# Column sums of the ternary weights moved behind state 3's fill, residual and biases moved to their place

**Profiler page.** One profiled execution on the slowest core, in us unless ns is written; L12 is line 12 of the kernel. 1 busy time (PEld: TensorE's weight loads), 2 busy tenths in 40 slices (PEclk: granted clock), 3 DMA queues, 4 the chain that ended last, 5 costly groups with the idle time before them and its releaser, 6 DMA issues.

```text
span 82.8 us, 1489 instructions; the slowest of 8 cores (81.6 to 82.8 us)
## 1 busy us (share of the span) xinstructions
PE 75.3 (91%) x520; PEld 64.3 (78%) x520; DVE 69.0 (83%) x117; ACT 61.0 (74%) x137; POOL 52.0 (63%) x44
## 2 busy tenths in 40 slices
PE   4979999988999789898999999999999999999750
PEld 4959854735688589797799989999989889898430
DVE  5089689788899889999999998998979552999960
ACT  2467897699999999999999999999903052363250
POOL 5405679905663999899999999899996000001500
PEclk9999999999999999999999999999999999999999
DMA  1997900000029999620000000000000000000003
GB/s 14 245 223 224 328 36 0 0 0 8 16 30 115 315 339 259 274 68 0 0 0 0 0 0 0 8 0 0 0 0 0 0 0 8 0 0 0 4 0 127
DMA packets 2631, 5.47 MB, mean 66 GB/s; under 512 B 432, under 2 KB 1344, under 8 KB 2496
## 3 DMA queue, kind: packets, MB, share of 16 engines
q1 hardware_dynamic: 2336, 4.98, 21.7%
q10 hardware_dynamic: 288, 0.39, 1.7%
HBM read 5.10 MB, written 0.28 MB: 65 GB/s over the span
## 4 chain that ended last, share of the span: by engine, by line
PE 69%; DVE 15%; issue 6%; DMA 4%; ACT 2%; DVEq 0%
PE psum L321 14%; PE psum L308 12%; PE psum L311 8%; DVE state L857 6%; PE psum L456 4%; PE psum L360 4%; DMA xin<-x 4%; PE psum L294 4%; PE psum L368 3%; PE psum L554 3%; PE psum L374 3%; PE psum L533 2%; PE psum L380 2%; PE psum L334 2%; DVE psum L839 2%
## 5 line engine op out<-in xcount | busy, mean ns | idle before, releaser
L1044 POOL TENSOR_TENSOR state<-state,c_rep 128x1024 f32<-128x1024 f32 (+1 forms) x17 | 34.8, 2061 | 2.2 <-DMA c_rep<-c_rows 1.4
L857 DVE TENSOR_TENSOR_SCAN state<-decay,psum 128x1024 f32<-128x1024 f32 (+1 forms) x13 | 25.3, 1949 | 1.0 <-PE psum L308 1.0
L631 ACT ACTIVATE decay<-dt,A_neg 128x254 f32<-128x254 f32 x48 | 20.2, 500 | 0.0
L308 PE MATMUL psum<-diag_b,dtuT 128*128 128x128 f32 x120 | 18.0, 279 | 0.8 <-DVE diag_b L902 0.4
L308 PEld LDWEIGHTS psum<-diag_b,dtuT 128*128 128x128 f32 x120 | 16.0, 191 | 2.2 <-DVE state L857 0.8
L321 PE MATMUL psum<-ident,state 128*128 128x128 f32 x120 | 15.6, 273 | 0.0
L321 PEld LDWEIGHTS psum<-ident,state 128*128 128x128 f32 x120 | 13.7, 141 | 1.3 <-issue 1.1
L311 PE MATMUL psum<-ident,scan_in 128*128 128x128 f32 x60 | 11.9, 274 | 0.6 <-DVE state L857 0.6
L572 ACT ACTIVATE scan_in<-dtuT,b_col 128x512 f32<-128x512 f32 x15 | 10.2, 715 | 0.0
L294 PE MATMUL psum<-ones 128*128 128x128 f32 x56 | 9.1, 322 | 1.0 <-DVE eps L750 1.0
L1052 POOL TENSOR_TENSOR x3b<-x,ffn_bias 128x256 f32<-128x256 f32 x2 | 1.5, 727 | 13.6 <-DVE x L957 13.6
(11 more groups left out here) (137 smaller groups left out, 119.6 us busy)
## 6 DMA issues: line engine op xcount, KB each, us to landing
c_rep<-c_rows SPq DMA_DIRECT2D x1, 1152.0 KB, 12.9
w_gate<-gate_w SPq DMA_DIRECT2D x1, 512.0 KB, 8.4
c_rep<-c_rows SPq DMA_DIRECT2D x1, 512.0 KB, 9.9
w_out<-out_proj_w SPq DMA_DIRECT2D x1, 512.0 KB, 13.7
w_x<-x_proj_w SPq DMA_DIRECT2D x1, 320.0 KB, 6.4
w_hid<-hid_w ACTq DMA_DIRECT2D x1, 256.0 KB, 4.4
w_hid<-hid_w SPq DMA_DIRECT2D x1, 256.0 KB, 4.6
w_dt<-dt_proj_w SPq DMA_DIRECT2D x1, 256.0 KB, 7.5
```

What stands on the lines that cost most here:

```text
L308: last = nc.tensor.matmul(to, dtuT[:, b, cols], diag_b[:, (made - 1) % DIAGS, :], start=True, stop=True)
L631: nc.scalar.activation(to, dt[:, m, :].rearrange("p (b t) -> p b t", b=NB)[:, :, 1:T], ACT.Exp, scale=A_neg[:, m, n:n + 1]).then_inc(decay ...
L857: nc.vector.tensor_tensor_scan(unit_states(k), by.rearrange("p c t -> p (c t)"), source, 0.0, ALU.mult, ALU.add).then_inc(scan_ok, 1)
L1044: nc.gpsimd.tensor_tensor(s, s, cs, ALU.mult).then_inc(prod_ok, 1)
```

**Timings so far.**

- time, median of 3 runs: 84.3 us (84.25 to 84.55)
- the profiled execution's own time: 84.57 us
- its span on the slowest core (of 81.6 to 82.8): 82.8 us
- TensorE busy: 75.3 us, 91%
- VectorE busy: 69.0 us, 83%
- ScalarE busy: 61.0 us, 74%
- GpSimd busy: 52.0 us, 63%
- chain that ended last: TensorE, VectorE, issue: 69%, 15%, 6%
- granted TensorE clock, 8 cores: 0.992 to 1.000

**Task.**

```python
# scan: state = state * exp(dt * A) + (dt * u) * B ;  y_t = sum over n of state * C
x = x + ((y + u * D) * silu(gate)) @ out_proj_w
x = x + wkv(w, u, layernorm(x), ctx)
scale = mean(abs(weight))
w_ste = weight + (clip(round(weight / (scale + EPS)), -1, 1) * scale - weight)
x = x + layernorm(x) @ w_ste.T + bias
```

**Modification.**

- The column sums of w_ste, two products with ones into bank 3, move from the tail to behind the fill of unit 8 (state 3). They wait for tern_ok 5 and b_ok.
- ScalarE writes the negative means to SBUF behind its inputs for unit 12; the first gate product of sequence 1, in the same bank behind unit 12's fill, waits for that. VectorE's centring reads the means from SBUF.
- In the tail, the residual of sequence 1 and the biases of sequence 0 take the place where the sums were; both stood behind the second pair of transposes before. The biases wait for a scan instead of z_ok. The product with w_cen waits for the centring instead of the residual.
- Both first parts of z are transposed into bank 0, and ScalarE copies them once both are there.

```diff
--- before.py
+++ after.py
@@ -43,6 +43,7 @@
 BY_BATCH = 4
 SUM_LAG = 5
 BOTH_BY_DIAGONAL = (5, 8)
+SUM_WEIGHTS_AFTER = 8
 
 
 def build_decoder(nc, x, ctxT, hid_w, gate_w, x_proj_w, dt_proj_w, out_proj_w, ffn_wT, ffn_b, vectors, out):
@@ -116,6 +117,7 @@
         w_ffn = sb("w_ffn", [P, CT, HID])
         w_ste = sb("w_ste", [P, CT, HID])
         w_cen = sb("w_cen", [P, CT, HID])
+        w_mean_neg = sb("w_mean_neg", [P, HID])
         ffn_bias = sb("ffn_bias", [P, HID])
         vec = sb("vec", [P, vectors.shape[1]])
         A_neg = sb("A_neg", [P, MT, NSTATE])
@@ -190,7 +192,7 @@
 
 
         psum = ctx.enter_context(nc.psum_tensor("psum", [P, 8, 512], F32))
-        z_bank = [7, 0, 4, 5]
+        z_bank = [0, 0, 4, 5]
         flat = psum[:, :, :].rearrange("p b c -> p (b c)")
 
         c_dram = nc.dram_tensor("c_rows", (NSTATE, TOK), F32, kind="Internal").ap()
@@ -218,7 +220,8 @@
         xnT_act = sem("xnT_act")
         products_ok, tap_sums = sem("products_ok"), sem("tap_sums")
         dtu_ok, dtu_tr, dtuT_ok = sem("dtu_ok"), sem("dtu_tr"), sem("dtuT_ok")
-        w_mean, w_cen_ok, key_tr, ratio_ok = sem("w_mean"), sem("w_cen_ok"), sem("key_tr"), sem("ratio_ok")
+        w_mean, w_mean_ok, w_cen_ok = sem("w_mean"), sem("w_mean_ok"), sem("w_cen_ok")
+        key_tr, ratio_ok = sem("key_tr"), sem("ratio_ok")
         gate_mm, gate_ok = sem("gate_mm"), sem("gate_ok")
         in_early, in_act, diag_act, diag_dve = sem("in_early"), sem("in_act"), sem("diag_act"), sem("diag_dve")
         decay_ok, ring_ok, scan_ok, prod_ok, sum_ok = (sem("decay_ok"), sem("ring_ok"), sem("scan_ok"), sem("prod_ok"),
@@ -325,7 +328,8 @@
             def z_transpose(j):
                 b, ms = gated_parts[j]
                 pe.wait_ge(zT_ok, 2 if j < 2 else j + 1)
-                pe.wait_ge(scan_ok, UNITS if j > 1 else LAST_OF_0 + 2)
+                if j > 1:
+                    pe.wait_ge(scan_ok, UNITS)
                 for m in ms:
                     last = nc.tensor.transpose(psum[:, z_bank[j], m * T:(m + 1) * T], zT[:, b, m * P:(m + 1) * P], ident[:, :])
                 last.then_inc(z_tr, 1)
@@ -438,14 +442,24 @@
                     nc.tensor.matmul(psum[:, b, m * P:(m + 1) * P], skipped[:, m, b * T:(b + 1) * T], ident[:, :],
                                      start=(m == 0), stop=True, is_transpose=True, skip_group_check=True)
 
+            def sum_weights():
+
+                pe.wait_ge(tern_ok, 5)
+                pe.wait_ge(b_ok, 1)
+                for c in range(CT):
+                    last = nc.tensor.matmul(psum[:, 3, 0:HID], ones[:, :], w_ste[:, c, :], start=(c == 0), stop=(c == CT - 1))
+                last.then_inc(w_mean, 1)
+
             summed = 0
             for k in range(RING_FROM, TAIL_FROM):
                 fill(k)
                 if k == RING_FROM + 1:
                     for b in reversed(range(NB)):
                         start_y(b)
+                if k == SUM_WEIGHTS_AFTER:
+                    sum_weights()
                 if k in GATE_AFTER:
-                    pe.wait_ge(b_ok, 1)
+                    pe.wait_ge(w_mean_ok, 1)
                     gate_chunk(1, GATE_AFTER.index(k))
                 while k > RING_FROM + 4 and summed <= k - SUM_LAG:
                     add_up(summed)
@@ -467,17 +481,9 @@
             def add_up_tail(k):
                 add_up(k, tail_sum[batches[k][0]])
 
-            def sum_weights():
-
-                pe.wait_ge(tern_ok, 5)
-                pe.wait_ge(gate_ok, 1)
-                for c in range(CT):
-                    last = nc.tensor.matmul(psum[:, 3, 0:HID], ones[:, :], w_ste[:, c, :], start=(c == 0), stop=(c == CT - 1))
-                last.then_inc(w_mean, 1)
-
             def set_biases(b):
 
-                pe.wait_ge(z_ok, 2)
+                pe.wait_ge(scan_ok, UNITS - 2)
                 for i in range(2 * CT):
                     nc.tensor.matmul(psum[:, 6 + b, i * T:(i + 1) * T], biasT[:, i // CT, i % CT * P:(i % CT + 1) * P], ident[:, :],
                                      start=(i == 0), stop=True, is_transpose=True, skip_group_check=True)
@@ -497,7 +503,8 @@
             add_up_tail(p0)
             residual(0)
             add_up_tail(l0)
-            sum_weights()
+            residual(1)
+            set_biases(0)
             z_transpose(0)
             z_transpose(1)
             add_up_tail(p1)
@@ -509,11 +516,8 @@
             out_product(3, 0)
             z_transpose(2)
             z_transpose(3)
-            pe.wait_ge(w_cen_ok, 1)
-            residual(1)
             for m in range(MT):
                 out_product(m, 1)
-            set_biases(0)
 
             def transposed_keys(b):
 
@@ -549,6 +553,8 @@
                 for c in range(CT):
                     last = nc.tensor.transpose(psum[:, 6 + b, c * P:(c + 1) * P], x3[:, b, c * P:(c + 1) * P], ident[:, :])
                 last.then_inc(x3_tr, 1)
+                if b == 0:
+                    pe.wait_ge(w_cen_ok, 1)
                 pe.wait_ge(x3T_ok, b + 1)
                 for c in range(CT):
                     last = nc.tensor.matmul(psum[:, 2 + b, 0:HID], x3T[:, c, b * T:(b + 1) * T], w_cen[:, c, :],
@@ -672,6 +678,9 @@
                 while by_act[ahead][0] <= needed:
                     scan_input(ahead)
                     ahead += 1
+                if k == SUM_WEIGHTS_AFTER + 3:
+                    act.wait_ge(w_mean, 1)
+                    nc.scalar.activation(w_mean_neg[:, :], psum[:, 3, 0:HID], ACT.Copy, scale=-1.0 / HID).then_inc(w_mean_ok, 1)
             for p in range(len(pairs)):
                 for m in range(MT):
                     tail_decays(p, m)
@@ -690,7 +699,7 @@
                 nc.scalar.activation(fade[:, c, 1:T], drop[:, c, 1:T], ACT.Exp, bias=w_min[:, c:c + 1]).then_inc(fade_ok, 1)
 
             for j, (b, ms) in enumerate(gated_parts):
-                act.wait_ge(z_tr, j + 1)
+                act.wait_ge(z_tr, max(j + 1, 2))
                 nc.scalar.activation(z[:, ms[0]:ms[-1] + 1, b * T:(b + 1) * T],
                                      psum[:, z_bank[j], ms[0] * T:(ms[-1] + 1) * T].rearrange("p (m t) -> p m t", t=T),
                                      ACT.Copy).then_inc(z_ok, 1)
@@ -913,10 +922,9 @@
                     nc.vector.tensor_tensor(s, s, cs, ALU.mult).then_inc(prod_dve, 1)
             def centre_weights():
 
-                dve.wait_ge(w_mean, 1)
-                means = psum[:, 3, 0:HID].rearrange("p (a o) -> p a o", a=1).broadcast_to((P, CT, HID))
-                nc.vector.scalar_tensor_tensor(w_cen[:, :, :], means, -1.0 / HID, w_ste[:, :, :],
-                                               ALU.mult, ALU.add).then_inc(w_cen_ok, 1)
+                dve.wait_ge(w_mean_ok, 1)
+                means = w_mean_neg[:, :].rearrange("p (a o) -> p a o", a=1).broadcast_to((P, CT, HID))
+                nc.vector.tensor_tensor(w_cen[:, :, :], w_ste[:, :, :], means, ALU.add).then_inc(w_cen_ok, 1)
 
             centre_weights()
             gated(2)
```

**Estimate beforehand.** TensorE was taken to bound the kernel without a gap from 38.13 to 69.9 us. A delay of 2.7 us less 0.87 us at the end gave +1.8 us, 84.3 to 86.1 us, range 85.2 to 87.0.

**After the run.** Run time went up by 4.7%.

| | before | after |
|---|---|---|
| time, median | 84.28 us (84.02 to 84.72, 6 runs) | 88.55 us (88.0 to 90.42, 6 runs) |
| ratio | | 1.0471 (95%: 1.0435 to 1.0507) |
| profiled execution: time, span | 84.57 us, 82.8 us | 88.21 us, 86.4 us |
| TensorE busy | 75.3 us, 91% | 77.3 us, 89% |
| VectorE busy, GpSimd busy | 69.0 us, 52.0 us | 68.8 us, 51.9 us |

What follows compares the result with a forecast made beforehand.

Steps and rivals of the forecast that it cites:

- TensorE would stand about 2.2 us for the weights and push back all scans behind it: Behind state 3's fill: TensorE waits about 2.2 us for GpSimd's addition, ending at 33.07, then spends 0.87 us on the sums.
- The whole delay up to the fill of state 7: State 7's fill, which waited for a scan until 38.13 us, was to start near 40.8: 2.7 us late.
- Nothing takes the delay back: From 38.13 to 69.9 us TensorE is the chain of waits without a gap, so the 2.7 us delay stays.
- A clock lowered by the standing would make it more: At TensorE's wait for the weights: a lowered clock would raise the +1.8 us sum; no size was given.
- The residual (0.43) and the biases (0.44) leave the stretch that ends the kernel and give 0.87 us in full: They leave 66.8 to 69.5 us, where TensorE sets the end, and replace the sums in the tail: 0.87 us gained.
- ScalarE's copy of the means and the centring from SBUF are off the path: ScalarE's extra copy and the centring from SBUF were claimed to be off the path, with no term in the sum.

**Why the prediction had the direction right and the size wrong.**

The change moved the column sums of the ternary weights from the tail to behind the fill of state 3, and the time went from 84.28 to 88.55 us. **The main cause is that TensorE stands there, for 2.50 us in the profile, until GpSimd has made the weights, and that on most cores its granted clock falls to about half (0.54 over 3.6 us).** The wait alone, put into the kernel before with nothing moved, lengthened the cores' spans by 2.0 us where the clock held and by 3.8 us where it fell. With the same sums two states later, where the weights are ready, the cores' median span is 81.9 us, that of the kernel before 82.0. (A core's span is the time from its first to its last instruction, some 2 us less than the time of the whole chip.)

- *TensorE would stand about 2.2 us for the weights and push back all scans behind it.* Right, and 2.50 us in the profile. The whole delay up to the fill of state 7 was put at 2.7 us, a little low. On the core whose clock held, the scans of states 3 and 6 are 10.21 us apart instead of 7.26: 2.95 us more. Of that, 2.04 us are the wait (9.30 us apart with the wait alone) and 0.91 us the sums.
- *Nothing takes the delay back, since in the kernel before the chain of waits is TensorE without a gap from the fill of state 7, at 38.13 us, to 69.9.* Right. From the fill of state 7 to the end it is 44.25 us instead of 44.67, and that difference is the tail's.
- *"A clock lowered by the standing would make it more".* This is the step that failed: it was named, and its price in the sum was zero. Two cores of the profile started state 3's scan at the same time and stood the same 2.28 us for the weights. On the one whose clock held the scans of states 3 and 6 are 10.21 us apart, on the other 11.85: 1.64 us for the clock. On the slowest core they are 12.08 us apart; 0.22 us of that is longer standing, and 1.65 us the clock. The other measure is the kernel in which products of ones fill most of the standing: no clock fell, the sums came no earlier, and its cores took 84.55 us against the changed kernel's 86.2 on the cores with the low clock: 1.65 us. The low clock hit 34 of the changed kernel's 48 cores and at least four in every execution, and as the time is that of the slowest core, every execution paid it.
- *The residual (0.43) and the biases (0.44) leave the stretch that ends the kernel and give 0.87 us in full.* This missed by half: 0.42 us. It lies behind the products of sequence 1, where the biases had stood (15.35 us from the products to the end instead of 15.74); up to the products nothing was gained (28.90 us from the fill of state 7 instead of 28.93). The residual of sequence 1 had run while ScalarE copied z, which the products behind it need anyway; without it TensorE waits for that copy. In two kernels with the sums behind state 5, one with the residual put back and one with it moved, the products start at 66.68 and 66.67 us, in spans of 82.0 us both. In the profile of before the sign was there: ScalarE's copies of z started at 66.61 us, the residual at 66.62, and the weight load of the products, at 67.04, had waited for the first copy.
- *ScalarE's copy of the means and the centring from SBUF are off the path.* Right: both are in the kernel with the sums behind state 5, which is not slower.

The sum with the measured terms is 2.95 us for the wait and the sums, 0.22 for the later weights of the slowest core, 1.65 for the clock, less 0.42: 4.4 us, by the profiled cores, where the medians differ by 4.27 us. That the two agree so well is partly luck: the two profiled executions differ by 3.64 us only, since state 3's scan, ahead of all that was changed, started 0.80 us earlier in the one after (30.11 us instead of 30.91). The prediction's sum was 2.7 - 0.87 = 1.8 us. The range's upper end, 87.0 us, held the time that the kernel would have had without the fall of the clock (86.85 us in the one execution, of the kernel with products of ones in the standing, whose whole time can be compared).

**What to carry to other kernels.**

Before moving work of an in-order engine ahead, find when its operands are ready in the trace, and compare that with when the engine reaches the new place: here 0.87 us of work, moved to a place 2.3 to 2.5 us too early, cost 4 us, and two states later it cost nothing, but gained nothing either. When TensorE gains a gap like this one in a full stretch, price the clock as a term of its own, and price it at the slowest core. A pass that leaves the critical stretch gives its time only if what follows was not waiting for another engine in its shadow.

**What the runs showed of the hardware.**

- The clock fell at gaps of 2.3 to 2.5 us, and not everywhere: on 34 of 48 cores of the changed kernel, and, with the wait alone put into the kernel before, on 17 of the 24 cores compared. The length of the gap does not tell the cores apart: in the profiled execution seven cores stood 2.28 us, and six of them fell while core 6 kept 1.00. What does is not shown. In the kernel before, and in the kernels without such a gap, no core compared had a mean under 0.99.
- On core 4 the fall came about 1.0 us after TensorE had gone back to work: the slices of 0.2 us up to 33.4 us still have 1.00, and the sums had started at 32.51. On the other six cores it came from 0.3 us before the start of the sums to 1.1 us behind it. What was slowed on core 4 were the fill of state 4 and the first additions, from about 33.5 to 36.9 us; on core 1, where the clock fell first, the sums as well (2.07 us instead of 1.13).
- Products that compute nothing kept the clock: 18 passes, 2.17 us, left a gap of 0.28 us, and on none of the 34 cores compared did it fall.
